# The first attention pipelined over separate PSUM banks, with zero matmuls ahead of its loop

**Trace summary.** The page is one execution under the profiler, slowest core; times in us unless marked ns, Lnnn a source line. Parts: engine busy times, 40 slices in busy tenths (PEclk is TensorE's granted clock), DMA queues, the critical chain, the costliest instruction groups (busy, mean ns, idle before and its releaser), DMA issues.

```text
span 335.1 us, 4513 instructions
## 1 busy us (share of the span) xinstructions
PE 277.6 (83%) x1593; PEld 205.1 (61%) x1593; DVE 232.4 (69%) x390; ACT 164.6 (49%) x327; POOL 106.2 (32%) x84
## 2 busy tenths in 40 slices
PE   5859599888889889999930658677989999999994
PEld 1447366566675657677520658675867777777773
DVE  2198745545624888777899999995686766667665
ACT  1036434444444757777421012116747677676772
POOL 4283000000000065563700641692043742752210
PEclk9565555555555999999975598799999999999998
DMA  7632000000000003020020000002002202000001
GB/s 169 217 103 85 3 2 1 2 0 2 2 0 2 0 8 118 1 65 0 1 65 1 0 0 0 2 0 63 2 0 64 63 3 63 0 2 0 0 3 64
DMA packets 3157, 9.82 MB, mean 29 GB/s; under 512 B 365, under 2 KB 365, under 8 KB 3069
## 3 DMA queue, kind: packets, MB, share of 16 engines
q1 hardware_dynamic: 3134, 9.52, 9.7%
HBM read 8.99 MB, written 0.52 MB: 28 GB/s over the span
## 4 chain that ended last, share of the span: by engine, by line
PE 61%; DVE 25%; ACT 5%; issue 4%; DMA 3%; POOL 2%; ACTq 0%; DVEq 0%; POOLq 0%
PE bank L255 60%; DVE negm L813 5%; DVE early L951 3%; DVE val L958 3%; DMA early<-in_cond_pack 3%; DVE probs L1005 2%; DVE val L968 2%; DVE bank L973 1%; DVE bank L986 1%; POOL probs L1107 1%; DVE g_lo L913 1%; POOL probs L1114 1%; ACT L559 1%; DVE val L980 1%; DVE cbs L922 1%
## 5 line engine op out<-in xcount | busy, mean ns | idle before, releaser
L913 DVE TENSOR_TENSOR g_lo<-bank,g_hi 128x512 fp32r<-128x512 f32 x96 | 66.2, 690 | 41.4 <-ACT bank L559 40.1
L1079 POOL TENSOR_TENSOR x<-x,weighted 128x512 f32<-128x512 f32 x26 | 33.6, 1292 | 77.5 <-DVE weighted L900 58.8
L559 ACT ACTIVATE g_hi<-bank 128x512 fp32r<-128x512 f32 x64 | 38.3, 599 | 28.9 <-PE bank L255 28.9
L255 PE MATMUL bank<-const,probs 128*128 128x128 f32 x184 | 28.1, 323 | 26.0 <-POOL probs L1114 26.0
L255 PE MATMUL bank<-g_hi,w_hi 128*128 128x512 f32 x96 | 41.2, 430 | 3.9 <-DVE g_lo L913 3.5
L255 PEld LDWEIGHTS bank<-const,probs 128*128 128x128 f32 x184 | 26.9, 236 | 26.5 <-POOL probs L1114 16.2
L255 PE MATMUL bank<-mo_hi,w_hi 128*128 128x512 f32 x96 | 38.7, 403 | 0.0
L559 ACT ACTIVATE bank<-bank 128x512 f32<-128x512 f32 x64 | 38.0, 594 | 0.0
L255 PE MATMUL bank<-mo_lo,w_hi 128*128 128x512 f32 x96 | 37.8, 394 | 0.0
L255 PE MATMUL bank<-mo_hi,w_lo 128*128 128x512 f32 x96 | 37.8, 394 | 0.0
L255 PE MATMUL bank<-g_hi,w_lo 128*128 128x512 f32 x96 | 37.5, 391 | 0.0
(11 more groups left out here) (140 smaller groups left out, 485.9 us busy)
## 6 DMA issues: line engine op xcount, KB each, us to landing
raw<-in_w_layer SPq DMA_DIRECT2D x8, 512.0 KB, 3.6
raw<-in_w_layer SPq DMA_DIRECT2D x8, 256.0 KB, 2.6
early<-in_cond_pack SPq DMA_DIRECT2D x1, 1145.6 KB
xT<-in_x_t SPq DMA_DIRECT2D x1, 512.0 KB, 10.2
out_t<-x SPq DMA_DIRECT2D x2, 256.0 KB, 2.1
const<-in_const_pack SPq DMA_DIRECT2D x1, 469.0 KB, 11.0
projp<-in_proj_pack SPq DMA_DIRECT2D x1, 449.5 KB, 9.4
selp<-in_sel_pack SPq DMA_DIRECT2D x1, 64.0 KB, 10.9
```

Source lines behind the costliest of these rows:

```text
L255: return nc.tensor.matmul(dst, lhs, rhs, start=start, stop=stop, **kw)
L559: return nc.scalar.activation(dst, src, func, **kw)
L913: v.tensor_tensor(g_lo[:, c % 3, :], bank[1 + c % 3][:], g_hi[:, c % 3, :].bitcast(F32), ALU.subtract).then_inc(lo_done, 1)
L1079: p.tensor_tensor(x1[:, tokens], before[:, tokens], weighted[:, j % 2, :], ALU.add).then_inc(acc_done, 1)
```

**Starting point.**

| | before |
|---|---|
| median of 3 runs | 336.18 us (334.83 to 338.97) |
| the profiled execution, own time | 336.96 us |
| its span | 335.1 us |
| mean granted TensorE clock | 0.813 of 2.4 GHz |
| TensorE (PE) busy | 277.6 us, 83% |
| VectorE (DVE) busy | 232.4 us, 69% |
| ScalarE (ACT) busy | 164.6 us, 49% |
| GpSimd (POOL) busy | 106.2 us, 32% |

**Reference program.**

```python
def first_block(x, cond):
    hs = x @ weight(cond) + bias(cond)                 # per batch, from a low-rank decoder
    Q = (hs @ q_w + q_b).reshape(B, S, 16, 8).transpose(0, 2, 1, 3)
    K = (hs @ k_w + k_b).reshape(B, S, 16, 4).transpose(0, 2, 1, 3)
    V = (hs @ v_w + v_b).reshape(B, S, 16, 4).transpose(0, 2, 1, 3)
    scores = einsum('bhsk,bhtk->bhst', Q[..., :4], K) / sqrt(4)
    ao = einsum('bhst,bhtv->bhsv', softmax(scores), V)
    mla_out = pad(ao) @ o_w + o_b                      # called mo in the kernel
    combine = top2_weights(softmax(mla_out @ router_w + router_b))
    h2 = gelu(mla_out @ w1 + b1) @ w2 + b2             # for each of 8 experts
    return hs + 0.3 * sum_e(combine * h2)
x = x + first_block(x, cond)
x = x + second_block(x)    # modulated projection, attention over heads, 8 experts of width 512
```

**Patch.**

- First scores take turns in banks 3 and 4, second scores in banks 5 and 6. The first scores of the next batches no longer wait for exponentials; each waits for the maxima taken from its bank two steps earlier.
- TensorE's list in the loop is interleaved: second scores of batch b, queries of batch b+2, first scores of b+1 and b+2, the weighted sums of batch b-1 and the projection of b-2. Five of the six logits that stood behind the loop are made in it.
- The inverse of the softmax sums is one `reciprocal` on VectorE; ScalarE's Ln and Exp and VectorE's Newton step are gone.
- VectorE takes the maxima of batch b+1, then normalises batch b-2, then writes the shifted queries of b+1. The split of the first half of `mo` moves behind the loop.
- `keep_warm(n, bank)` issues n matmuls of zeros, 128x512 in f16. There are now 8 ahead of the projection units, 2 ahead of each of the 11 units and 6 at each of two places between the units and the loop; those of the loop are 0.

```diff
-LOGIT_BANK = (6, 7)
+S1_BANKS = (3, 4)
+S2_BANKS = (5, 6)
+AV_BANK, MISC = 7, 0
+SPREAD_AT, MO_AT = 0, 128
+LOGIT_AT = ((MISC, 256), (7, 0))
...
-MAX_AFTER = 1
...
+HEAD_FILL, UNIT_FILL, RAMP_FILL = 8, 2, 6
+SCORE_FILL, SUMS_FILL = 0, 0
...
             pe.wait_ge(wstack_done, 1)
+            keep_warm(HEAD_FILL, bank[7])
...
                 tokens = slice(half * HALF, (half + 1) * HALF)
+                keep_warm(UNIT_FILL, dst)
                 if kind == "k":
...
             def first_scores(b, r):
 
-                if b >= 1:
-                    pe.wait_ge(exp_done, 4 * (b - 1) + r + 1)
+                n = 4 * b + r
+                if r == 0:
+                    pe.wait_ge(q_hi, b + 1)
+                if n >= len(S1_BANKS):
+                    pe.wait_ge(mx_done, n - len(S1_BANKS) + 1)
+                if r == 0 and b >= 2:
+                    keep_warm(SCORE_FILL, bank[S1_BANKS[n % len(S1_BANKS)]])
                 rows = slice(32 * r, 32 * r + 8)
                 for G in range(GROUPS):
-                    m = mm(bank[3 + r][:, 128 * G:128 * (G + 1)], hi16[rows, b % 2, 128 * G:128 * (G + 1)],
+                    m = mm(bank[S1_BANKS[n % len(S1_BANKS)]][:, 128 * G:128 * (G + 1)],
+                           hi16[rows, b % 2, 128 * G:128 * (G + 1)],
                            kop[rows, G, SEQ * b:SEQ * (b + 1)], tile_position=(32 * r, 0))
                 m.then_inc(s1_mm, 1)
...
+            def second_scores(b, r):
+
+                n = 4 * b + r
+                if r == 0:
+                    pe.wait_ge(q_done, b + 1)
+                if n >= len(S2_BANKS):
+                    pe.wait_ge(exp_done, n - len(S2_BANKS) + 1)
+                rows = slice(32 * r, 32 * r + 32)
+                for G in range(GROUPS):
+                    m = mm(bank[S2_BANKS[n % len(S2_BANKS)]][:, 128 * G:128 * (G + 1)],
+                           kop[rows, G, SEQ * b:SEQ * (b + 1)],
+                           qop[rows, b % 2, 128 * G:128 * (G + 1)], tile_position=(32 * r, 0))
+                m.then_inc(s2_mm, 1)
+
             def sums(b, G):
 
-
+                if G == 0:
+                    pe.wait_ge(exp_done, 4 * (b + 1))
+                    if b == 0:
+                        pe.wait_ge(v_done, 1)
+                    else:
+                        pe.wait_ge(av_read, b)
+                    keep_warm(SUMS_FILL, bank[AV_BANK])
                 cols = slice(128 * G, 128 * (G + 1))
                 for r in range(4):
...
             def spread_sums(b):
 
                 pe.wait_ge(av_read, b + 1)
-                if b >= 1:
-                    pe.wait_ge(ao_done, b)
-                mm(bank[0][:, 0:SEQ], PP("spread"), av[:, b % 2, :]).then_inc(sums_mm, 1)
+                if b == 0:
+                    pe.wait_ge(demod_done, 1)
+                else:
+                    pe.wait_ge(mo_done, b)
+                mm(bank[MISC][:, SPREAD_AT:SPREAD_AT + SEQ], PP("spread"), av[:, b % 2, :]).then_inc(sums_mm, 1)
...
             queries(0)
+            queries(1)
             for u in range(len(UNITS) - len(PROJ_BANKS), len(UNITS)):
                 pe.wait_ge(*unit_free(u))
-            pe.wait_ge(q_hi, 1)
             for r in range(4):
                 first_scores(0, r)
+            keep_warm(RAMP_FILL, bank[AV_BANK])
             minus_max(0)
+            for r in range(2):
+                first_scores(1, r)
+            keep_warm(RAMP_FILL, bank[AV_BANK])
             for b in range(BATCH):
+                second_scores(b, 0)
+                second_scores(b, 1)
+                if b + 2 < BATCH:
+                    queries(b + 2)
+                second_scores(b, 2)
                 if b + 1 < BATCH:
-                    queries(b + 1)
-                pe.wait_ge(q_done, b + 1)
-                for r in range(4):
-
-                    rows = slice(32 * r, 32 * r + 32)
-                    for G in range(GROUPS):
-                        m = mm(bank[3 + r][:, 128 * G:128 * (G + 1)], kop[rows, G, SEQ * b:SEQ * (b + 1)],
-                               qop[rows, b % 2, 128 * G:128 * (G + 1)], tile_position=(32 * r, 0))
-                    m.then_inc(s2_mm, 1)
-
-                if b == 1:
-                    pe.wait_ge(demod_done, 1)
+                    first_scores(b + 1, 2)
+                second_scores(b, 3)
+                if b >= 3:
+                    logits(0, b - 3)
+                if b >= 2:
+                    spread_sums(b - 2)
+                if b + 1 < BATCH:
+                    first_scores(b + 1, 3)
                 if b >= 1:
-                    spread_sums(b - 1)
+                    sums(b - 1, 0)
+                    sums(b - 1, 1)
+                if b + 1 < BATCH:
+                    minus_max(b + 1)
+                if b >= 1:
+                    sums(b - 1, 2)
+                    sums(b - 1, 3)
                 if b >= 2:
                     output_projection(b - 2)
-
-                if b + 1 < BATCH:
-                    pe.wait_ge(q_hi, b + 2)
-                    for r in range(4):
-                        first_scores(b + 1, r)
-                if b == 0:
-                    pe.wait_ge(v_done, 1)
-                if b >= 2:
-                    pe.wait_ge(mo_done, b - 1)
-                pe.wait_ge(exp_done, 4 * (b + 1))
-                for G in range(GROUPS):
-                    sums(b, G)
-                    if b + 1 < BATCH and G == MAX_AFTER:
-                        minus_max(b + 1)
-            for t in range(BATCH - 2):
-                logits(0, t)
-            spread_sums(BATCH - 1)
+                if b + 2 < BATCH:
+                    first_scores(b + 2, 0)
+                    first_scores(b + 2, 1)
+            for G in range(GROUPS):
+                sums(BATCH - 1, G)
+            logits(0, BATCH - 3)
+            spread_sums(BATCH - 2)
             output_projection(BATCH - 2)
             logits(0, BATCH - 2)
+            spread_sums(BATCH - 1)
             keep_warm(4, bank[3])
             output_projection(BATCH - 1)
             keep_warm(2, bank[3])
...
-            def inverse_sums(b):
-
-                act.wait_ge(sums_mm, b + 1)
-                if b >= 1:
-                    act.wait_ge(ao_done, b)
-                activate(rz[:], bank[0][:, 0:SEQ], ACT.Ln).then_inc(log_done, 1)
-                act.wait_ge(log_done, b + 1)
-                activate(rz[:], rz[:], ACT.Exp, scale=-1.0).then_inc(inv_done, 1)
...
             for b in range(BATCH):
-                if b + 1 < BATCH:
-                    query_parts(b + 1)
-                if b >= 1:
-                    read_values(b - 1)
                 for r in range(4):
                     act.wait_ge(s2_mm, 4 * b + r + 1)
                     if b >= 2 and r == 0:
                         act.wait_ge(av_mm, b - 1)
-                    activate(probs[:, b % 2, r, :], bank[3 + r][:], ACT.Exp,
+                    activate(probs[:, b % 2, r, :], bank[S2_BANKS[(4 * b + r) % len(S2_BANKS)]][:], ACT.Exp,
                              scale=float(KPH) ** -0.5).then_inc(exp_done, 1)
+                if b + 2 < BATCH:
+                    query_parts(b + 2)
+                if b >= 1:
+                    read_values(b - 1)
                 if b >= 2:
                     first_output(b - 2)
-                if b >= 1:
-                    inverse_sums(b - 1)
             read_values(BATCH - 1)
-            inverse_sums(BATCH - 1)
             first_output(BATCH - 2)
...
             def normalise(b):
 
+                dve.wait_ge(sums_mm, b + 1)
+                v.reciprocal(rz[:], bank[MISC][:, SPREAD_AT:SPREAD_AT + SEQ]).then_inc(inv_done, 1)
                 dve.wait_ge(inv_done, b + 1)
-                link(v.tensor_tensor(newton[:], bank[0][:, 0:SEQ], rz[:], ALU.mult))
-                link(v.scalar_tensor_tensor(newton[:], newton[:], 2.0, rz[:], ALU.subtract, ALU.mult))
-                v.scalar_tensor_tensor(ao[:, SEQ * b:SEQ * (b + 1)], av[:, b % 2, :], -1.0, newton[:],
-                                       ALU.mult, ALU.mult).then_inc(ao_done, 1)
+                v.tensor_tensor(ao[:, SEQ * b:SEQ * (b + 1)], av[:, b % 2, :], rz[:], ALU.mult).then_inc(ao_done, 1)
...
-            for b in range(BATCH):
+            def maxima_of_scores(b):
+
                 for r in range(4):
-
                     dve.wait_ge(s1_mm, 4 * b + r + 1)
                     if b >= 2 and r == 0:
                         dve.wait_ge(negm_mm, b - 1)
                     v.tensor_reduce(negm[:, b % 2, :, 32 * r + 16:32 * r + 17],
-                                    bank[3 + r][:].rearrange("p (g t) -> p g t", g=GROUPS),
+                                    bank[S1_BANKS[(4 * b + r) % len(S1_BANKS)]][:].rearrange("p (g t) -> p g t", g=GROUPS),
                                     AX.X, ALU.max, negate=True).then_inc(mx_done, 1)
+
+            def shifted_queries(b):
+
                 dve.wait_ge(negm_mm, b + 1)
                 dve.wait_ge(q_hi, b + 1)
```

(45 more changed lines are left out.)

**After the run.**

| | before | after |
|---|---|---|
| median | 336.84 us (4 runs) | 342.53 us (4 runs, 340.63 to 343.04) |
| the profiled execution, own time | 336.96 us | 342.33 us |
| its span | 335.1 us | 340.1 us |
| mean granted TensorE clock | 0.813 | 0.831 |

A forecast was written before the change was run, and what follows sets the result against it. It took TensorE at 1.2 GHz as the first attention's bound, VectorE once the clock is 2.4 GHz. 336.2 - 18 (loop) - 2 (work behind it) + 6 (zeros and pipeline start) = 322 us, range 314 to 339.

The forecast's parts named there:

- I expect it to be still high when the loop begins and to stay there.: First attention's loop: TensorE's clock, raised by zero matmuls in the head, stays at 2.4 GHz; eight batches save 18 us.
- the strongest rival: Loop: small matmuls, 88% busy, never raised the clock; if it falls again, 340 us; no separate chance given.
- 3.4 to 4 us of TensorE work at the high clock: First attention: the 6.8 us of TensorE work in a batch become 3.4 to 4 at 2.4 GHz.
- VectorE would set the pace at 5.6 us: First attention at the high clock: VectorE, 4.8 us of work, bounds a batch at 5.6 us with waits.
- The order's 1.0 us a batch: First attention: TensorE idles 1.32 of 10 us; better order alone saves at most 13%, 8 us over eight batches.
- The longer pipeline's start: Start of the pipelined first attention: costs 2 us more.
- The work behind the loop: After the loop: runs at the high clock, gains a batch's sums and a split in series; 2 us saved.
- The zeros' cost: Zero matmuls: about 4 us where VectorE does not hide them.
- The reciprocal of 128 columns: VectorE in each batch: 1.0 us, estimated from 0.36 us for 32 columns.
- VectorE's work of a batch: First attention: maxima and shifted queries 3.5 us; with a product near 0.3 and the reciprocal 1.0, 4.8 us.
- The way to the other side: Loop clock falls again: order returns only 4 us, 42 zeros cost 8 or more, 340 us; no separate chance given.

**Why the prediction was wrong.**

The changed kernel took 1.6% longer (ratio 1.0158, 1.0081 to 1.0234) where 4% less was forecast. It is slower than before mainly by the time of the zero matmuls ahead of the loop, in which TensorE does nothing else and which buy no clock in the loop. With none of the 42 and the pipelined order kept, the kernel took 337.75 us, 1.0023 of before (0.9983 to 1.0064): the zeros cost 1.35%, 4.5 us. The traces show it too: with the zeros the second scores of batch 0 start 5.0 us later (44.56 against 39.58), and the span is 4.6 us longer. It is slower than forecast mainly because the loop stayed at 0.50: 18 of the 20 us between 322 and 342.5 are the gain that a high clock was to bring there.

**The step that failed: "I expect it to be still high when the loop begins and to stay there."** This carried 18 of the 20 us of gain. The first half came true: in the profile after, the loop was entered at 1.00 (44 to 46 us). It did not stay: the clock is 0.50 from 48 us on, with TensorE busy 10.00 of 10 us from 62 to 72. With twelve more zeros in the two gaps of the loop's first turn the clock was 1.00 until 52 us and 0.51 in the next 8 us, all busy; with the zeros put into the old kernel it was 1.00 in the units and 0.50 from 48 to 92 us. I had inferred it from a stretch of the second attention that kept 1.00 with 0.54 of 2 us busy. That stretch has other matmuls (f32, 128 columns, on the whole array); those of this loop are largely on 32 rows or 32 columns of it. That this is the reason is not shown: in the profile before, the projection units, on the whole array, kept TensorE busy 7.73 of 8 us (26 to 34 us) at 0.50. The zeros that raised the clock are on the whole array, f16 and 512 columns wide, and no run separates the three. Nor is the loop always at 0.50: in two runs it rose to 1.00 for about 4 us with no zeros near, and fell again. The evidence against my step stood in the profile before: TensorE was busy 8.68 of 10 us in the loop, and every slice of it shows 0.50. I named it as the strongest rival and gave it too small a chance.

The Trainium skill (TensorE: Matmul & The Clock Gate, "Part 1: The HAM clock gate") lets the clock go by how busy TensorE was and names idle gaps as what loses it. By that rule the loop after, with TensorE busy 24.00 of 24 us from 60 to 84 us, would run at 2.4 GHz; it was granted 0.50 there, and the measurement decides.

**What would hold the clock, and its price.** Four zero matmuls a batch in the loop gave a mean clock of 0.61 and 347.9 us. Twelve gave 0.92 in the mean, 1.00 over two whole batches, and 345.5 us: 7.67 us for a batch at 1.00, 2.79 of them zeros. So at this price the clock is worth nothing: 7.67 us with it, 7.96 without, and more where it lapses. I had forecast 3.4 to 4 us of TensorE work at the high clock by halving; without the zeros it is 4.9. The matmuls by themselves nearly halve (8 second scores from 0.57 to 0.33 us, 8 first scores from 0.40 to 0.24, 16 of the sums from 1.01 to 0.57), but from the queries to the logits it takes 1.55 us against 2.01: the second scores of r = 2 wait there for ScalarE's exponential of those of r = 0, 0.6 us, since the change gives second scores two banks. Whether VectorE would set the pace at 5.6 us no run shows: with the zeros in it, TensorE did. The nearest is a batch of the run without zeros in which the clock rose to a mean of 0.75: it took 6.39 us, with waits of 0.6 us for ScalarE's exponential and 0.7 for VectorE's maximum on its chain.

**The order's 1.0 us a batch.** The idle time did vanish, as forecast (1.3 of 10 us to none), but the period went from 7.86 to 7.96 us: TensorE's own work rose from 6.8 to 7.96. The timeline of before, from the second scores of a batch on,

```profile
69.78 0.64 PE L255 MATMUL bank<-qop,kop 32*128 32x128 f16 x16
70.70 0.79 PE L255 MATMUL bank<-av,projp 128*128 128x128 f32 x2 [0.28 <-ACT av L559]
71.29 0.64 PE L255 MATMUL bank<-early,const 128*128 128x128 f32 x2
71.85 1.42 PE L255 MATMUL bank<-kop,hi 8*128 8x128 f16 x16
73.20 1.08 PE L255 MATMUL bank<-probs,val 128*32 128x128 f32 x16
```

and of after (the second and first scores of 73.78 to 74.74 in part)

```profile
66.78 0.59 PE L259 MATMUL bank<-const,mo 128*128 128x8 f32 x2
67.23 0.77 PE L259 MATMUL bank<-av,projp 128*128 128x128 f32 x2
67.94 0.60 PE L259 MATMUL bank<-kop,hi 8*128 8x128 f16 x4
68.47 1.08 PE L259 MATMUL bank<-probs,val 128*32 128x128 f32 x16
...
71.03 0.80 PE L259 MATMUL bank<-early,const 128*128 128x128 f32 x2
71.76 0.62 PE L259 MATMUL bank<-kop,hi 8*128 8x128 f16 x8
72.16 0.64 PE L259 MATMUL bank<-qop,kop 32*128 32x128 f16 x8
72.73 1.11 PE L259 MATMUL bank<-ts,wst 128*128 128x128 f32 x4
73.78 0.60 PE L259 MATMUL bank<-qop,kop 32*128 32x128 f16 x4
...
74.74 0.59 PE L259 MATMUL bank<-const,mo 128*128 128x8 f32 x2
```

show where, start to start: logits, which stood behind the loop, 0.45; first and second scores 2.46, in six pieces of one kind each, not 1.99 in two; the spreading and the projection 1.44, not 1.15. With pieces of one kind put side by side, and no zeros, TensorE's work was 7.32 us a batch. Under half of the 0.64 us came back: the period was 7.68 us, with 0.36 of a new wait for VectorE's maxima, and the kernel took 335.13 us, 0.9932 of before (0.9892 to 0.9971). The Trainium skill (TensorEngine Tiling, "Key Properties") says that changing the tiling mode drains TensorE. The runs fit it and do not isolate it: the interleaved list changes between whole array, row tiles and column tiles nine times a batch, the grouped one seven, but the same edit also puts scores on different row groups next to each other (all first and second scores take 1.94 us then, not 2.46).

**The smaller terms.** The longer pipeline's start was put at 2 us more; without the zeros the second scores of batch 0 start 0.4 us later than before. The work behind the loop was to give 2 us back; from the second scores of batch 7 to the routing it took 1.8 us more.

**What was right, and what was luck.** The zeros' cost was forecast as about 4 us where VectorE does not hide them, and is 4.5. The reciprocal of 128 columns was estimated at 1.0 us and takes 0.95 to 0.97, and VectorE's work of a batch, forecast as 4.8 us, is 4.8 (four maxima at 0.69, 0.74 for the shifted queries, 0.95 and 0.29). The way to the other side, that the clock falls again, is what happened, and its chance was too small. That its 340 us lie near 342.5 is in part luck: it had the order give back 4 us, which gave nothing (1.0023), and the zeros cost 8 or more, which cost 4.5. Within the 4.5 us, the share of head and ramp moved between executions: in the profile after, the second scores of batch 0 start at 44.56 with the clock at 0.50 in most of the ramp, in three other runs of the same list up to there at 43.97, 42.43 and 42.35, in the last two with the clock at 1.00.

**What to carry to other kernels.**

Before paying for a warm clock, look at a stretch of the loop itself: where it is busy without a gap and still granted 0.50, zeros ahead of it are lost, and zeros within it must be paid in every batch (2.79 of 7.67 us here). Where TensorE is the bound, count a new order by TensorE's start-to-start times and not by the idle it removes, and keep matmuls of one tiling together (7.32 us of work a batch against 7.96 here). A deeper pipeline shows a shorter loop, of which part is work moved out of its first batches and behind its end: compare the time to the first instruction of the next stage.

**What the runs showed of the hardware that was not expected.**

- TensorE without a gap for 8 us after a stretch at 1.00 was granted 0.51, and in the loop of the changed kernel it was granted 0.50 while busy 10.00 of 10 us; the same loop with twelve full-array zero matmuls a batch was granted 1.00 over 15.35 us, and 0.62 in 4 us of another stretch, busy 4.00 of 4.
- The clock granted to one and the same list of instructions differs between executions: the twelve zeros of the ramp ran mostly at 0.50 in one and at 1.00 in two others, which moved the loop's start by 2.1 us (44.56 against 42.43 and 42.35).
